# Moving the second normalisation, the amplitude weights and the path weights of an adaLN transformer layer into the attention's steps, and three batches' sines ahead of the fourth's

## The chip, the cores and the metric

The kernel runs on one core of a Trainium2 chip. The metric is the device time in microseconds of one execution of the whole program; lower is better. TensorE, VectorE (DVE), ScalarE (ACT), GpSimd (POOL) and SyncE (SP, which issues the DMAs) run side by side and are ordered by semaphores alone.

## The reference

Two layers are applied to x of shape (4, 512, 256). Layer 0, where the change lies, is an attention of 16 heads of 128 with an ALiBi mask and then a feed-forward part:

```python
h = _layernorm(x) * (1 + ca) + sa
x = x + ga * attention(h)                      # 16 heads
h = _layernorm(x) * (1 + cb) + sb              # the second normalisation
amp = sigmoid(h @ amp_w + amp_b)
ph = tanh(h @ ph_w + ph_b) * pi
h = (cos(ph) + sin(ph)) * amp
for l in range(2):
    e = h @ ent_w[l] + ent_b[l]
    h = _layer_norm(h + e @ ent_pw[l] + ent_pb[l], ln3_g[l], ln3_b[l])
    t = einsum('bsd,pdf->pbsf', h, path_w[l]) + path_b[l][:, None, None, :]
    mod = cos(phase[l]) + sin(phase[l])
    h = _layer_norm(h + sum(t * mod[:, None, None, :], axis=0), ln4_g[l], ln4_b[l])
x = x + gb * h
```

ca, sa, ga, cb, sb and gb are columns of silu(c) @ wmod, one set for each batch. Layer 1, with one attention head and a gated feed-forward part whose weights come from a table of 16 values, is not touched.

## The kernel before, in words

All matmuls that carry precision are made of three float16 products: each operand is split into a high and a low part, and `split3` (L99) multiplies hi x hi, hi x lo and lo x hi. The high parts are ScalarE's, the low parts VectorE's or GpSimd's.

**The attention** (first block, L598 to L1160) is written out in 64 steps, one for each batch and head, n = 16 b + head, by `run_steps`, with two steps more that only drain. Each engine has a `step` function, and the order inside it is the order on that engine. In step n TensorE makes head n's scores, the next head's q and k, a piece of the values, the output projection of head n-2 and the context of head n-1. VectorE masks the scores (L959), makes the context's low part (L964), the inverse of the sums (L968, L972), q's and k's low parts (L888, L893), and decodes a part of layer 1's table weights (L929, L938). ScalarE takes the exponentials (L788) and the high parts. GpSimd makes the mask of the next head (L693), multiplies by the inverses (L707) and makes the low parts of the probabilities (L713). SP issues four transposing DMAs a step (L662); they turn the probabilities for the context. In steps 0 to 11 the weights of later head groups are split as well (`chunk_hi`, `chunk_lo`, L412).

**The first normalisation** of batches 1 to 3 is spread over the steps by tables (`STAT_AT`, `COMBINE_AT`, `SCALE_AT`, `PIECE_AT`): VectorE's statistics of a tile (L444), six small instructions that combine four tiles, the power on GpSimd (L453) in the same step, ScalarE's scaling (L475), and four pieces, each with two transposes on TensorE, two instructions on ScalarE and a low part of 128x256 on GpSimd (L500). Batch 1 has its statistics and its combination in step 0, batch 2 combines in step 16 and batch 3 in step 32. In steps 2 to 5 of batches 1 to 3 GpSimd adds the last batch's output to x, a tile a step (L736), and in the first of them, a boundary step, VectorE reads two output banks (L941).

**Other work in the steps.** In step 12 SP loads the phase and ln4 rows, spread to all partitions, and the amplitude and phase weights `amph`. In step 56 (`NSTEP - 8`) it loads layer 0's two entangling weights, `entwT` and `entpw`, 1 MB each, ahead of the step's transposes (L655, L656).

**The preparation** (second block, L1292 on) begins after a barrier at 608.85 us. It makes what the stages need:
- the second normalisation `ln1` of all four batches, in two pairs (statistics L270, inverse L300, scaling L278, transposes L326, modulation L287, high part L316, low part L308);
- `amph_hi` (ScalarE, L1373) and `amph_lo` (VectorE, L1632); the sine of the phases, spread over 128 partitions (L1376), and the products of the path weights with it on GpSimd (L1330, L1334);
- z(b), 24 matmuls of 512 columns for each batch (L99), followed by sigmoid and tanh on ScalarE (L1387, `z_act`) and a wrap of the angle (L1392);
- four stage weights W(i): even ones as matmuls of `entwT` and `entpw` (L1513), odd ones as matmuls of the two path products with a scaled identity (L1517, four for each of two halves), each with an identity added (L1519). ScalarE copies and centres them (L1402, L1406) and makes the high parts;
- four bias rows (`stage_row`, L1539 on TensorE; `bias_row`, L1417 to L1421 on ScalarE; L1652, L1656 on VectorE);
- after all of these the sines (`sine` L1439, `sine_times` L1674, `sine_hi` L1445, and the low parts L1338 and L1679).

TensorE's order is W(0), turns of batches 0 and 1, z(0), turns of 2 and 3, z(1), W(1), row 0, z(2), W(2), row 1, z(3), W(3), row 2, row 3.

**The stages** are 16 units, u = 4 stage + batch, of 32 matmuls of 256 columns (L1581). Each is followed by statistics on VectorE (L1693), the power on GpSimd (L1356), high and low parts (L1461, L1707) and two transposing DMAs, which unit u + 4 waits for; in the last stage by the gated addition to x (L1715). Behind them comes layer 1.

## Time and profile before

| | us |
|---|---|
| median of 3 runs | 1031.08 |
| lowest and highest of them | 1025.94, 1031.86 |
| the profiled execution's own time | 1016.11 |
| its span, first to last instruction | 1014.3 |
| attention, up to the barrier | 608.85 |
| preparation, up to the stages' first matmul | 82.48 |
| the sixteen stage units | 74.77 |
| everything behind them | 248.2 |

The span of the profiled execution and the 1.8 us around it make up its own time. A row of a timeline gives the start, the duration, the engine, the line and what is written and read; in square brackets stands how long the engine was idle ahead of it and what ended that. PE is TensorE, and PEclk its granted clock, 1.00 being 2.4 GHz and 0.50 1.2 GHz. SPq is SyncE's queue.

### The profile page before, as it was taken

How to read it: one execution, taken by the hardware profiler on the slowest of the kernel's cores; microseconds unless marked ns; L12 is line 12 of the kernel's file. 1: busy time of each engine (PE TensorE's matmuls, PEld its weight loads, DVE VectorE, ACT ScalarE, POOL GpSimd, SP SyncE). 2: the span in 40 equal slices, each digit the busy share in tenths (PEclk: the TensorE clock that was granted, in tenths of full speed). 3: DMA queues.
4: the chain of work that ended last, by engine and by line, in shares of the span. 5: the costliest groups of instructions: out<-in, count | busy, mean ns of one | idle time of the engine just before them, and what ended most of it. 6: DMA issues, size and time to landing. Idle time of an engine off the chain costs nothing. (4 is left out here: it accounts for less than half of the span.)

```text
span 1014.3 us, 17118 instructions
## 1 busy us (share of the span) xinstructions
PE 919.0 (91%) x5577; PEld 537.0 (53%) x5577; DVE 758.4 (75%) x1799; ACT 591.8 (58%) x1375; POOL 649.4 (64%) x790
## 2 busy tenths in 40 slices
PE   7999999999999999999998948897994979969998
PEld 5655555555555556555555525454452545634555
DVE  6878998988899888888887889418779745584222
ACT  4788777788777777777776724555330444424221
POOL 2678888999888999888987833406524413555231
PEclk9999999999999999999999987898996899989999
DMA  9556564344444443533455423001860000000001
GB/s 346 149 122 136 138 145 75 67 75 79 79 79 79 79 76 76 79 76 74 78 121 108 79 52 146 1 1 12 169 136 2 1 0 1 0 21 1 22 21 41
DMA packets 206198, 77.11 MB, mean 76 GB/s; under 512 B 198659, under 2 KB 198821, under 8 KB 205094
## 3 DMA queue, kind: packets, MB, share of 16 engines
q1 hardware_dynamic: 206118, 76.12, 34.4%
q8 instruction: 40, 0.66, 0.3%
q14 instruction: 40, 0.33, 0.1%
HBM read 25.74 MB, written 2.11 MB: 27 GB/s over the span
## 5 line engine op out<-in xcount | busy, mean ns | idle before, releaser
L713 POOL TENSOR_TENSOR parts<-prob,parts 128x512 f16<-128x512 f32 (+3 forms) x256 | 247.5, 986 | 14.1 <-ACT parts L779 4.1
L707 POOL TENSOR_SCALAR prob<-prob,sinv 128x512 f32<-128x512 f32 (+3 forms) x256 | 158.5, 619 | 76.3 <-DVE sinv L968 58.0
L788 ACT ACTIVATE prob<-prob,smin 128x512 f32<-128x512 f32 (+3 forms) x256 | 140.5, 550 | 53.8 <-DVE smin L959 53.8
L779 ACT ACTIVATE parts<-prob 128x512 f16<-128x512 f32 (+3 forms) x256 | 120.1, 469 | 59.7 <-POOL prob L707 49.2
L959 DVE CUSTOM_DVE_ANT_0 prob<-bank,alibi 128x512 f32<-128x512 f32 (+3 forms) x256 | 111.1, 486 | 16.1 <-PE bank L99 10.0
L1156 PE MATMUL bank<-turned,v_hi 128*128 128x128 f16 (+3 forms) x512 | 103.2, 301 | 10.6 <-DMA turned<-parts 10.4
L99 PE MATMUL bank<-hT_hi,wqk_hi 128*128 128x512 f16 x256 | 97.7, 382 | 0.4 <-DVE hT_lo L500 0.2
L99 PE MATMUL bank<-hT_lo,wqk_hi 128*128 128x512 f16 x256 | 97.5, 381 | 0.0
L99 PE MATMUL bank<-hT_hi,wqk_lo 128*128 128x512 f16 x256 | 97.5, 381 | 0.0
L888 DVE SCALAR_TENSOR_TENSOR q_lo<-bank,bcol,q_hi 128x512 f16<-128x512 f32 x64 | 47.9, 748 | 47.5 <-ACT q_hi L756 47.2
L929 DVE TENSOR_SCALAR onehot<-idx,entry,lutb 128x1072 f16<-128x1072 f16 x120 | 82.4, 728 | 0.1
L1141 PE MATMUL bank<-wo_hi,ctx_hi 128*128 128x256 f16 x256 | 70.4, 275 | 9.4 <-DVE ctx_lo L964 6.1
L99 PE MATMUL bank<-k_hi,q_hi 128*128 128x512 f16 (+3 forms) x256 | 73.7, 301 | 4.2 <-DVE q_lo L888 3.9
L1156 PE MATMUL bank<-turned,v_lo 128*128 128x128 f16 (+3 forms) x256 | 77.3, 302 | 0.0
L99 PE MATMUL bank<-k_lo,q_hi 128*128 128x512 f16 (+3 forms) x256 | 76.8, 300 | 0.0
L99 PE MATMUL bank<-k_hi,q_lo 128*128 128x512 f16 (+3 forms) x256 | 73.5, 300 | 0.0
L1141 PE MATMUL bank<-wo_hi,ctx_lo 128*128 128x256 f16 x256 | 70.4, 275 | 0.0
L1141 PE MATMUL bank<-wo_lo,ctx_hi 128*128 128x256 f16 x256 | 70.4, 275 | 0.0
L693 POOL TENSOR_TENSOR alibi<-dist,slopes 128x512 f32<-128x512 f32 x64 | 66.4, 1038 | 0.1
L771 ACT ACTIVATE ctx_hi<-bank,bcol 128x512 f16<-128x512 f32 x64 | 43.7, 683 | 32.5 <-PE bank L1156 32.0
L1964 POOL TENSOR_TENSOR mT_lo<-prod,mT_hi 128x512 f32 (+3 forms) x24 | 27.8, 1158 | 50.8 <-ACT mT_hi L1985 50.8
L1156 PEld LDWEIGHTS bank<-turned,v_hi 128*128 128x128 f16 x512 | 45.4, 98 | 27.5 <-DMA turned<-parts 15.4
(282 smaller groups left out, 2418.4 us busy)
## 6 DMA issues: line engine op xcount, KB each, us to landing
stage<-in_wqk SPq DMA_DIRECT2D x8, 512.0 KB, 4.1
turned<-parts SPq DMA_TRANSPOSE x256, 2.8
idx<-in_idx SPq DMA_DIRECT2D x1, 2144.0 KB, 14.2
stage<-in_wv SPq DMA_DIRECT2D x4, 512.0 KB, 6.1
stage<-in_wo SPq DMA_DIRECT2D x4, 512.0 KB, 4.1
gate<-gate_rows SPq DMA_DIRECT2D x4, 512.0 KB, 4.4
entwT<-in_entwT SPq DMA_DIRECT2D x2, 1024.0 KB, 7.3
entpw<-in_entpw SPq DMA_DIRECT2D x2, 1024.0 KB, 9.6
```

What stands on the lines that cost most here:

```text
L99: ins = pe.matmul(out, a, b, start=(i == 0), stop=(i == len(terms) - 1), **kw)
L693: g.tensor_tensor(alibi[slot][:], dist[:], slopes[:, ds(head, 1)].broadcast_to([P, S]), ALU.mult).then_inc(s_alibi, 1)
L707: g.tensor_scalar(part, part, sinv[:, t:t + 1], PS, ALU.mult, ALU.mult).then_inc(s_norm, 1)
L713: g.tensor_tensor(prob_part(1, t), prob[:, SOFF[t]:SOFF[t] + (t + 1) * P], prob_part(0, t), ALU.subtract).then_inc(s_plo0, 1)
L771: act.activation(ctx_hi[:], ctx_bank[:, :], ACT.Identity, bias=bcol[:, ds(2 * H + out_h, 1)]).then_inc(s_chi, 1)
L779: act.activation(prob_part(0, t), prob[:, SOFF[t]:SOFF[t] + (t + 1) * P], ACT.Copy).then_inc(s_phi0, 1)
L788: act.activation(part, part, ACT.Exp, bias=smin[:, t:t + 1], scale=-1.0, accum_out=ssum[:, t:t + 1]).then_inc(s_exp, 1)
L888: v.scalar_tensor_tensor(q_lo[:], q_bank[:, :], bcol[:, ds(head, 1)], q_hi[:], ALU.add, ALU.subtract).then_inc(s_qlo, 1)
L929: v.tensor_scalar(out, idx16[:, r * DCHUNK:(r + 1) * DCHUNK], entry[:, ds(m, 1)], lutb[:, 1 + part, ds(m, 1)], ALU.is_equal, ALU.mult).the ...
L959: v.tensor_tensor_reduce(prob[:, SOFF[t]:SOFF[t] + w], score_out[t], alibi[r % 2][:, S - w:S], 1.0 / (WS * WS), 3e38, ALU.add, ALU.min, sm ...
L1141: ins = pe.matmul(oa[t // 2][:, (t % 2) * D:(t % 2 + 1) * D], ch[:, t * P:(t + 1) * P], wh[:, out_h, :], start=(out_first and t % 2 == 0 a ...
L1156: ins = pe.matmul(ctx_bank[:, j * P:512], vp[:, slot, j, col:col + HD], turned_part(part, j), start=(j == 3 and i == 0), stop=(j == 0 and ...
```

## The change

The tables of normalisations get three more entries, `NORMS` 4 to 6: the second normalisation of batches 0 to 2 runs in the attention's steps like the first, its pieces in steps 31 to 34, 43 to 46 and 59 to 62, and takes its columns from `norm_cols`. The statistics are taken two tiles a step, and the entries of batches 2 and 3 start in steps 8 and 17. The modulation and the halves work as before, but wait until x is final (`s_xadd`) and until the batch's keys and values are made (`s_kmm`, `s_vmm`), since they write over the batch's `hT`.

The sine of the phases is taken at the start on four partitions and goes through DRAM (`sine_rows`). The path weights are loaded in steps 12 and 13, the spread sine rows, the ln4 rows and `amph` in 14, 15 and 16. GpSimd multiplies the path weights by the sines in the steps of `PATH_AT`, adds the two products, and adds the identity; so W(1) and W(3) lie finished in SBUF, and TensorE no longer makes them. The high part of the amplitude weights is made in step 36, the low part in step 49. `entwT` and `entpw` of layer 0 are loaded in halves in steps 61 and 62, and their place is now that of the value weights.

In the preparation only batch 3 is normalised, VectorE instead of ScalarE centres the weights and wraps the angle (two instructions of 128x1024 for a batch instead of ScalarE's absolute value), the bias rows of a layer share one bank, and all four engines have new orders. z(3) uses other banks than z(0) to z(2). The gate products of GpSimd (L1344, L1348) stand ahead of the sines' low parts.

```diff
-    for nb in (2, 3):
-        first = 16 * nb - 20
-        STAT_AT.update({first + i: (nb, (i,)) for i in range(4)})
-        COMBINE_AT[first + 4] = nb
-        SCALE_AT.update({first + 5 + i: (nb, (i,)) for i in range(4)})
-        PIECE_AT.update({first + 9 + i: (nb, i) for i in range(4)})
+    NORMS = ((0, 0), (0, 1), (0, 2), (0, 3), (1, 0), (1, 1), (1, 2))
+    NORM_FIRST = {2: 8, 3: 17, 4: 26, 5: 38, 6: 54}
+    for seq, first in NORM_FIRST.items():
+        STAT_AT.update({first + i: (seq, (2 * i, 2 * i + 1)) for i in range(2)})
+        COMBINE_AT[first + 2] = seq
+        SCALE_AT.update({first + 3 + i: (seq, (2 * i, 2 * i + 1)) for i in range(2)})
+        PIECE_AT.update({first + 5 + i: (seq, i) for i in range(4)})
+    PATH_AT = {17: (0, "product", 0, 0), 26: (0, "product", 0, 1), 27: (0, "product", 1, 0), 28: (0, "product", 1, 1),
+               29: (0, "sum", 0), 30: (0, "sum", 1), 38: (1, "product", 0, 0), 39: (1, "product", 0, 1),
+               40: (1, "product", 1, 0), 41: (1, "product", 1, 1), 42: (1, "sum", 0), 47: (1, "sum", 1),
+               48: (0, "identity"), 49: (1, "identity")}
+    AMPH_HI_AT, AMPH_LO_AT = 36, 49
...
@@ attention, sync engine
             sp.dma_start(cT[:], A["cT"]).then_inc(s_c, 16)
+            sp.dma_start(phase4[:], A["rows"][:, R_PHASE * D:(R_PHASE + LE * PWN) * D].rearrange(
+                "o (r d) -> (o r) d", d=D)).then_inc(s_phin, 16)
...
                 if n == 0:
                     sp.wait_ge(s_modp, 3)
+                    sp.wait_ge(s_ph, 5)
+                    sp.dma_start(sine_rows, turn4[:]).then_inc(s_phout, 16)
+                    sp.wait_ge(s_phout, 16)
...
                 if n == 12:
                     sp.wait_ge(s_modp, len(MOD_GROUPS))
-                    for r0, rn in ((R_PHASE, 4), (R_LN4G, 2)):
...
-                if n == NSTEP - 8:
-                    sp.wait_ge(s_wlo, len(chunks))
-                    sp.wait_ge(s_nlo, piece_done(B - 1, 3))
...
-                    sp.dma_start(entwT[0][:], A["entwT"][:, 0]).then_inc(s_ent[0], 16)
-                    sp.dma_start(entpw[0][:], A["entpw"][:, 0]).then_inc(s_ent[0], 16)
+                if 12 <= n < 12 + LE:
+                    sp.dma_start(path[:, n - 12], A["path"][:, n - 12]).then_inc(s_path, 16)
...
+                if n in (61, 62):
+                    sp.wait_ge(s_vmm, VALUE_UNITS)
+                    part = slice((n - 61) * EC // 2, (n - 60) * EC // 2)
+                    sp.dma_start(entwT[0][:, part, :], A["entwT"][:, 0, part, :]).then_inc(s_ent[0], 16)
+                    sp.dma_start(entpw[0][:, part, :], A["entpw"][:, 0, part, :]).then_inc(s_ent[0], 16)
@@ attention, GpSimd
+                if n in PATH_AT:
+                    l, what, *at = PATH_AT[n]
+                    if what == "product":
+                        p_, c = at
...
+                        piece = path[:, l, p_, c, :]
+                        g.tensor_tensor(piece, piece, rows[:, l * PWN + p_, :], ALU.mult).then_inc(s_pathm, 1)
...
@@ attention, ScalarE
+            act.preload_act_table(ACT.Sin)
+            act.wait_ge(s_ph, 3)
+            act.activation(turn4[:], turn4[:], ACT.Sin, scale=-TWO_PI).then_inc(s_ph, 1)
+            act.preload_act_table(ACT.Exp)
...
+                if n == AMPH_HI_AT:
+                    act.wait_ge(s_amph, 16)
+                    act.wait_ge(s_pathm, 6)
+                    act.activation(amph_hi[:], amph[:], ACT.Copy, scale=WS).then_inc(s_ahi, 1)
@@ attention, VectorE
+                if n == AMPH_LO_AT:
+                    v.wait_ge(s_ahi, 1)
+                    v.wait_ge(s_pathm, 12)
+                    for w in range(2):
+                        v.scalar_tensor_tensor(amph_lo[:, w].rearrange("p k d -> p (k d)"),
...
@@ preparation, ScalarE
+            weight(1)
+            weight(3)
+            z_act(0)
+            for c in range(KT):
+                act.wait_ge(s_ltq, c + 1)
+                act.activation(hT_hi[:, c, last_tokens], tq1[:, c, :], ACT.Copy).then_inc(s_lhi, 1)
+            weight(0)
+            z_act(1)
+            weight_hi(1)
+            weight_hi(3)
+            weight_hi(0)
+            z_act(2)
+            bias_row(0)
+            bias_row(1)
+            act.preload_act_table(ACT.Sin)
             sine(0)
-            for b in range(1, B):
-                sine(b)
-                sine_hi(b - 1)
-            sine_hi(B - 1)
+            sine(1)
+            sine_hi(0)
+            sine(2)
+            sine_hi(1)
+            act.preload_act_table(ACT.Sigmoid)
+            z_act(3)
+            act.preload_act_table(ACT.Sin)
+            sine_hi(2)
+            weight(2)
+            weight_hi(2)
+            sine(3)
+            bias_row(2)
+            bias_row(3)
+            sine_hi(3)
@@ preparation, TensorE
+                pe.wait_ge(s_wc, weight_done(i))
+                pe.wait_ge(s_browm, 2)
+                if i % 2:
+                    pe.wait_ge(s_rf, i)
...
+            z(0)
...
             stage_w(0)
-            ln1.tensor(pe, 0)
-            pe.wait_ge(s_alo, 1)
-            z(0)
-            ln1.tensor(pe, 1)
             z(1)
-            stage_w(1)
-            pe.wait_ge(s_path, 32)
-            stage_row(0)
             z(2)
-            stage_w(2)
+            stage_row(0)
             stage_row(1)
             z(3)
-            stage_w(3)
+            stage_w(2)
             stage_row(2)
             stage_row(3)
@@ preparation, VectorE
+            def wrap(b):
...
+                v.tensor_scalar(wrapped[:], th, 0.75, -2.0, ALU.is_gt, ALU.mult).then_inc(s_wrap, 1)
+                v.wait_ge(s_wrap, 2 * b + 1)
+                v.scalar_tensor_tensor(th, wrapped[:], 0.25, th, ALU.add, ALU.add).then_inc(s_wrap, 1)
...
+            sine_times(0)
+            sine_times(1)
+            sine_lo(0)
+            sine_times(2)
+            sine_lo(1)
+            sine_lo(2)
+            wrap(3)
+            weight_centre(2)
+            weight_lo(2)
+            row_mean(2)
+            row_lo(2)
+            row_mean(3)
+            row_lo(3)
+            sine_times(3)
+            sine_lo(3)
```


## Rows read from the trace of the kernel before

**Rows 1.** The page: busy time of each engine, and TensorE's granted clock over 40 slices.

```profile
PE 919.0 (91%) x5577; PEld 537.0 (53%) x5577; DVE 758.4 (75%) x1799; ACT 591.8 (58%) x1375; POOL 649.4 (64%) x790
...
PEclk9999999999999999999999987898996899989999
```

**Rows 2.** The windows view of seven steps of the attention: stretch, us, busy times, clock.

```profile
core 0: us, PE busy (x) PEld busy (x) DVE busy (x) ACT busy (x) POOL busy (x), PEclk, DMA share, GB/s
263.00:271.50 8.50, 8.50 (x56) 5.07 (x55) 7.49 (x19) 6.28 (x16) 7.36 (x10) 1.00 0.41 79
202.00:210.50 8.50, 8.50 (x57) 5.07 (x55) 7.47 (x19) 6.83 (x17) 7.39 (x10) 1.00 0.40 78
219.20:227.90 8.70, 8.70 (x58) 5.31 (x57) 7.47 (x19) 7.04 (x18) 8.01 (x11) 1.00 0.39 75
175.10:184.60 9.50, 9.50 (x65) 5.79 (x63) 9.44 (x24) 6.28 (x16) 7.34 (x10) 1.00 0.43 84
113.20:122.40 9.20, 9.20 (x63) 5.68 (x62) 9.19 (x20) 7.42 (x18) 8.03 (x10) 1.00 0.60 136
192.90:202.00 9.10, 7.73 (x47) 4.30 (x46) 8.43 (x21) 6.77 (x17) 8.11 (x11) 1.00 0.40 62
531.20:542.80 11.60, 10.08 (x64) 5.49 (x63) 7.35 (x19) 6.16 (x16) 7.11 (x10) 1.00 0.84 179
```

**Rows 3.** The groups view, shapes apart, and one instruction of VectorE's timeline.

```profile
L736 POOL TENSOR_TENSOR x<-x,osum 128x256 f32<-128x256 f32 x12 | 8.7, 727 | 0.0
...
L500 POOL TENSOR_TENSOR hT_lo<-tq,hT_hi 128x256 f16<-128x256 f32 x12 | 8.0, 670 | 0.0
...
L444 DVE BATCH_NORM_STATS2 stats<-x 128x6 f32<-128x256 f32 x16 | 6.0, 406 | 2.3 <-DMA x<-in_x 2.3
...
L453 POOL TENSOR_TENSOR rstd<-vareps,mhalf 128x4 f32<-128x4 f32 x4 | 5.0, 1259 | 5.2 <-DVE vareps L349 5.2
...
619.23 1.22 DVE L1632 SCALAR_TENSOR_TENSOR amph_lo<-amph,amph_hi 128x1024 f16<-128x1024 f32 x1
```

**Rows 4.** The timeline: SP loads layer 0's weights, and ScalarE a step later.

```profile
527.33 0.45 SPq L655 DMA_DIRECT2D entwT<-in_entwT  x1
...
538.03 0.63 ACT L779 ACTIVATE parts<-prob 128x512 f16<-128x512 f32 x1 [3.85 <-DMA turned<-parts]
```

**Rows 5.** The windows view after the attention, columns as in rows 2.

```profile
608.85:691.33 82.48, 65.13 (x280) 37.58 (x281) 43.18 (x100) 46.05 (x89) 22.92 (x21) 0.85 0.12 45
691.33:766.10 74.77, 72.22 (x512) 40.14 (x512) 60.51 (x170) 24.20 (x56) 35.95 (x42) 0.95 0.55 108
731.45:766.10 34.65, 34.59 (x256) 19.60 (x256) 28.25 (x87) 11.40 (x27) 9.46 (x10) 1.00 0.58 116
653.68:658.87 5.19, 5.19 (x25) 2.46 (x25) 0.55 (x2) 3.34 (x7) 0.00 (x0) 1.00 0.00 0
644.40:650.30 5.90, 5.89 (x16) 4.06 (x17) 3.04 (x3) 0.98 (x5) 2.58 (x2) 0.50 0.01 3
```

**Rows 6.** TensorE's timeline after the attention: start, us, and the idle time before.

```profile
658.87 3.62 PE L1513 MATMUL bank<-entpw,entwT 128*128 128x256 f32 x16
...
675.68 3.61 PE L1539 MATMUL bank<-entpw,cols 128*1 128x256 f32 x16
...
681.64 1.02 PE L1539 MATMUL bank<-wst,cols 128*1 128x256 f32 x4
691.36 0.37 PE L1581 MATMUL bank<-wst_hi,hT_hi 128*128 128x256 f16 x1 [8.69 <-issue]
...
711.89 0.40 PE L1581 MATMUL bank<-wst_hi,fT_hi 128*128 128x256 f16 x1 [1.73 <-DMA fT_lo<-xn_lo]
```

**Rows 7.** ScalarE's timeline ahead of the stages.

```profile
682.97 0.37 ACT L1417 ACTIVATE wrow<-bank 1x256 f32<-1x256 f32 x1 [0.54 <-DVE brow_lo L1656]
...
684.61 1.28 ACT L1435 ACT_TABLE_LOAD   x1
685.91 2.19 ACT L1439 ACTIVATE tanh<-tanh,quarter_turn 128x1024 f32<-128x1024 f32 x2
```

More of the change, by code:

```diff
@@ L1609, in _ @@
         def _(v):
-            ln1.free_slots(v)
-            v.sem_inc(s_act2, 4)
+            tiles = slice(LASTB * TB, B * TB)
+            for t in range(TB):
+                v.bn_stats(stats[:, LASTB * TB + t, :], x[:, LASTB * TB + t, :]).then_inc(s_lstat, 1)
+            v.wait_ge(s_lstat, TB)
+            combine_stats(v, s_lstat, LASTB, TB, EPS).then_inc(s_lvar, 1)
             for i in range(2):
@@ L1631, in _ @@
[L1631 to L1640 removed]
+            v.wait_ge(s_lrstd, 1)
@@ L1641, in weight_mean, with weight_centre @@
+            for t in range(TB):
+                i = LASTB * TB + t
+                v.tensor_scalar(xq1[:, t, :], x[:, i, :], mean[:, i:i + 1], rstd[:, i:i + 1], ALU.subtract, ALU.mult
+                                ).then_inc(s_lxn, 1)
+            def weight_centre(i):
+                n = W_ORDER.index(i)
+                v.wait_ge(s_wf, KT * (n + 1))
                 v.tensor_scalar(wmean[:, i, :], wsum[:, i, :], -1.0 / D, None, ALU.mult).then_inc(s_wmean, 1)
+                v.wait_ge(s_wmean, n + 1)
+                for c in range(KT):
+                    v.tensor_scalar(wst[i][:, c, :], wst[i][:, c, :], wmean[:, i, c:c + 1], None, ALU.add
+                                    ).then_inc(s_wc, 1)
```

404 lines of the change are left out of this document (216 added, 188 removed).

## The prediction

> **What bounds the kernel now.** The page comes first: TensorE is busy 91% of the span, and in the slices of the attention its granted clock is full; behind the attention it falls for the first time [rows 1]. So there are two regimes, and the windows view prices both. A plain step of the attention (263.0 to 271.5) takes 8.5 us and TensorE is busy for all of it, VectorE for 7.5, ScalarE 6.3, GpSimd 7.3 [rows 2]. TensorE is the bound there, GpSimd and VectorE have about 1 us of room each, and a micro-second of TensorE's costs a micro-second. The stretch from 608.85 (the attention's barrier) to 691.33 (first matmul of the stages) is the preparation: 82.5 us, of which TensorE is busy 65.1 at a mean clock of 0.85 [rows 5]. The last wait in it is 8.69 us long and ends at the first stage [rows 6]: ScalarE still made bias rows, loaded the sine's table and took the sines in that time [rows 7]. The sixteen stage units after it take 74.8 us, but the last eight only 34.65, that is 4.33 each [rows 5].
>
> **What the change removes, and the new preparation.** All from 608.85 as zero. Gone from here are the normalisation of three batches, the amplitude weights' split, the path products, and with the added path weights the matmuls of W(1) and W(3). Batch 0 can thus be multiplied at once. The terms:
>
> z of one batch takes 5.2 us at full clock (653.68 to 658.87) [rows 5]. After a pause the clock is at half: one restart stayed there for 5.9 us (644.40 to 650.30) [rows 5]. The other restarts in my rows don't say how long, so I take 4.5, bounds 0 to 5.9; half of it is lost: 2.2. z(0) then ends at 7.4. Batch 3's statistics, scaling and inverse on VectorE and GpSimd (four 0.41 statistics, the 1.26 power, four scalings alike) need some 5 and lie beside it [rows 3]. Its eight transposes take 1.0. W(0) is two groups of sixteen matmuls of 3.6 [rows 6], 7.4 with the overlap: 15.8. z(1) and z(2), 5.2 each: 26.2. Row 0 (3.6 and 0.6 [rows 6], 4.1 overlapped): 30.3. Row 1 now shares a bank with row 0, so it waits for ScalarE's copy, 0.6, and takes 2.0: 32.9.
>
> From there ScalarE leads, since its order puts three batches' sines ahead of batch 3. Bias row 1 takes 1.6 (682.97 to 684.61), a table load 1.3, a sine 1.1 [rows 7]. So: bias row 34.5, load 35.8, two sines 38.0, split of batch 0 39.3, sine 40.4, split 41.6, load 42.9, z's four activations of batch 3 45.4, load 46.7, split of batch 2 47.8, and W(2) copied 48.6. VectorE then wraps batch 3: two instructions of 128x1024, the nearest of which took 1.22 [rows 3], and centres W(2), 0.9: 51.5. TensorE ended z(3) and W(2) at 45.7, so it stands idle for 5.8 us: this is the new wait. Row 2 starts at a half clock: 5.1 and 2.2 lost, 58.8. Row 3 waits for the copy (0.6) and takes 2.0: 61.4. The stages begin there. I bound this start by 57 (no clock lost, wrap cheaper) and 66 (both restarts 5.9 us cold, ScalarE 2 us late).
>
> A check from the other side: 21 us less than 82.5. Idle time falls from 17.4 to some 6.5, W(1) and W(3) had eight path matmuls and their idents each, and three batches' transposes go; with those and less cold time the 21 is filled.
>
> A rule of the Trainium skill speaks against this order. Measured first: the table load at 684.61 takes 1.28, and the next activation starts at 685.91 [rows 7], so a switch costs 1.3. ScalarE: Activation LUTs, What ACT_TABLE_LOAD costs, says that every switch to another set also costs a drain of about 1.38 us, 2.66 in all. By that rule the three switches in the chain would cost 4.1 us more, and it is a rival below.
>
> **The stages.** Before, the first unit began cold after 8.69 us idle, and the fifth waited 1.73 us for the transposes of the first [rows 6]; the first eight took 40.1, 5.5 more than the last eight [rows 5]. Now TensorE comes from row 3 with its clock up. VectorE's last sine ends about 65.7, when the first unit's matmuls are just done (61.4 and 4.3), and GpSimd has the gate rows behind it already. I take sixteen times 4.33 and 0.9 of waits: 70.2. The stages end at 131.6 where they ended at 157.3: **25.6 gained**, bounds 19 and 30.
>
> **What it costs in the attention.** Three more normalisations, twelve products, sums and four identity adds go in.
> - Twelve more transposed pieces: a step with one takes 8.7 against 8.5 [rows 2]. Four lie in steps where TensorE isn't full. 2.0, bounds 1.6 and 2.4.
> - Combining the statistics: the step 175.1 to 184.6 takes 9.5, 1.0 over a plain one [rows 2]. There are four such steps (19, 28, 40, 56) where there were two, and one at step 10. Steps 8 to 11 are VectorE's (9.2 of 9.2 busy, 113.2 to 122.4), so there it costs VectorE's whole excess, 9.4 less 7.5. 4.0 less 2.0 and 1.9: 3.9.
> - Statistics of two tiles a step, 0.81 [rows 3]: in full in steps 8 and 9 and in the boundary step 18 (already 9.1, 192.9 to 202.0 [rows 2]), 2.2; elsewhere inside VectorE's room of 1.0.
> - GpSimd's products, sums and halves at 0.73 and 0.67 [rows 3]: one to a step. The step 202.0 to 210.5 holds an addition of 0.73 and is 8.5 [rows 2]: nothing. Steps 28 and 40 hold a product beside the power (1.26): 0.3 each, bounds 0 and 0.7. Without that cover each product costs its 0.73.
> - The amplitude weights' high part on ScalarE at the end of step 36, a 1.1 instruction like a sine [rows 7]: 0.3, bounds 0 and 1.1. The low part on VectorE at step 49, 1.2 [rows 3], stands ahead of the context's low part and of the sums' inverses, which GpSimd and the output matmuls wait for: 0.7, bounds 0.2 and 1.2.
> - DMAs. SP issued layer 0's two weights, 2 MB, ahead of step 56's transposes, and ScalarE then waited 3.85 for a transpose [rows 4]; that step took 11.6, 3.1 over [rows 2], with time lost at TensorE's clock too. Now 1 MB goes ahead of each of steps 61 and 62. I take 0.6 for each: 1.2 less 3.1 is -1.9, bounds -3.1 and +3.1. The path, row and amplitude loads go out one to a step in 12 to 16; 1.3 MB went together in step 12 with no row of a stall beside it: 0, bound 1.5.
> - The start: one small DMA more ahead of x, an issue like the 0.45 [rows 4]. The phases' sine with its two table loads lies in ScalarE's idle time before the first weights land. 0.5, bounds 0.4 and 3. SP's wait for the sine rows' way out ends before step 0's first transpose.
>
> Sum: 2.0 + 3.9 + 2.2 + 0.6 + 0.3 + 0.7 - 1.9 + 0.5 = **8.3 lost**, bounds 4 and 17. Net 17.3 gained. The profiled execution took 1016.1 (span 1014.3), so the sum stands against that: 998.8. It lies 1.5% under the median of the runs, 1031.1; I take the difference over as it is: 1013.8.
>
> **Rivals.**
> - GpSimd becomes the attention's bound. It gets 12 x 0.67, 12 x 0.73, four halves of that and three powers with their products (1.46): 22.7 us [rows 3]. For it: it is busy 7.3 of 8.5, and what is idle may be the latency between its instructions. If 22 of it came through, 1013.8 would become 1035.8, slower than before; it turns slower from 17.3 of the 22.7. Against it: the steps 202.0 and 219.2, with one such instruction more, follow TensorE [rows 2].
> - The loads stall steps 61 and 62 as they did step 57, 3.1 each instead of 0.6: 1018.8. For it: the stall is plain in rows 4. Against it: half the bytes at a time.
> - The stages keep their 74.8 us, VectorE being still late with the last sines: 1018.4. Against it: its own work of 28.3 in 34.65 [rows 5] leaves it room to catch up.
> - The table switches at the page's price: 1017.9. The row of this trace is against it.
> - The change doesn't do what it says, the norms in the steps holding up the next batch's projections: their pieces come steps ahead, so little speaks for it.
>
> **How the numbers follow.** My forecast 0.62; GpSimd's rival 0.05; the loads 0.14; the stages 0.12; the switches 0.02; the rest 0.05. All but the first rival lie under 1020.8, which is 1% under the median, about what a measurement of this kernel can tell from no change. Since the terms of the attention can add up to 9 more, faster 0.82, same 0.14, slower 0.04. The range: the favourable bounds of half the terms give 1004, the loads and the attention's upper bounds together 1025.
>
> **What would show it.** Right: the first stage matmul about 61 us behind the barrier; one idle of 5 to 6 us ahead of row 2 and a half clock after it; eight units of 4.3 from the start; steps of 8.7 with pieces and 9.5 with a combine; steps 61 and 62 under 9.5. Wrong: plain product steps (26, 27, 39) over 8.7, an attention that ends more than 12 us later, or a ScalarE that pauses over 0.3 us behind a table load.

## The result, and the profile after

| | us |
|---|---|
| median after, 4 runs | 994.14 (991.84 to 995.11) |
| median before, 4 runs beside it | 1028.51 (1024.27 to 1031.86) |
| ratio | 0.9665 [0.9618, 0.9711] |
| profiled execution, before and after | 1016.11 and 991.84 (spans 1014.3 and 990.1) |
| forecast | 1013.8, range 1004 to 1025 |

The change is faster, by 34.4 us where 17.3 were forecast, and outside the range. Part of the 34.4 is luck: 89 later executions of the kernel before have a median of 1023.2 (experiment 1), and against that the gain is 29.0. The ratios here leave out executions over 1.5% above the fastest of their kernel; medians and ranges count all. The page of the changed kernel, its lines answering to [rows 1]:

```profile
PE 908.8 (92%) x5553; PEld 530.8 (54%) x5553; DVE 751.7 (76%) x1799; ACT 597.0 (60%) x1396; POOL 648.3 (65%) x809
...
PEclk9899999999999999999999998989996989989999
```

TensorE is busy 10.2 us less, and the slices behind the attention hold fewer places under 9. The windows of seven steps of the attention (columns as in rows 2; each window, there too, runs from VectorE's first masking of a step to that of the next): one with a piece, one with a product, a combine (step 28), a combine where VectorE was full (10), the step of the amplitude's low part (49), a boundary with statistics (18), and the step that the load had stalled (57):

```profile
239.90:248.60 8.70, 8.70 (x58) 5.27 (x56) 7.48 (x19) 7.04 (x18) 8.17 (x11) 1.00 0.39 75
266.00:274.50 8.50, 8.50 (x56) 5.08 (x55) 8.12 (x21) 6.28 (x16) 7.77 (x10) 1.00 0.41 79
282.90:292.40 9.50, 9.50 (x64) 5.75 (x63) 9.47 (x25) 6.28 (x16) 8.97 (x13) 1.00 0.43 84
125.20:135.50 10.30, 8.82 (x57) 5.03 (x56) 10.27 (x26) 7.71 (x18) 9.30 (x12) 1.00 0.82 149
466.60:477.00 10.40, 9.64 (x64) 5.58 (x63) 9.43 (x21) 6.16 (x16) 7.98 (x12) 1.00 0.47 89
195.30:205.00 9.70, 8.55 (x55) 4.90 (x54) 9.52 (x22) 6.27 (x16) 9.17 (x13) 1.00 0.35 68
539.80:548.10 8.30, 8.05 (x52) 4.59 (x51) 7.33 (x20) 6.92 (x18) 7.46 (x10) 1.00 0.35 65
```

8.7, 8.5 and 9.5 are as forecast. But the 9.5 of a combine is VectorE's time, not TensorE's: TensorE is busy for all of it, with 64 matmuls where the step of 8.5 has 56. From its own first score matmul to that of the next step, TensorE takes 8.45 in step 16 of the kernel before (a combine, 9.5 in rows 2) and 8.45 and 8.62 in steps 28 and 29 of the changed one:

```profile
174.14:182.59 8.45, 8.45 (x55) 5.04 (x54) 7.43 (x22) 6.28 (x16) 6.29 (x9) 1.00 0.40 79
```

```profile
281.89:290.34 8.45, 8.45 (x55) 5.04 (x54) 8.42 (x24) 6.28 (x16) 7.92 (x12) 1.00 0.41 79
290.34:298.96 8.62, 8.62 (x55) 4.95 (x54) 7.65 (x19) 5.73 (x15) 8.09 (x12) 1.00 0.48 78
```

Steps 10 and 49 are the dear ones, 10.3 and 10.4, with TensorE idle for 1.5 and 0.8 of them; the load's step is 8.3 where it was 11.6 [rows 2], 8.9 where it was 10.6 by TensorE's own steps.

Then the preparation, the stages, their second half and the half-clock stretch in the preparation, against [rows 5]:

```profile
613.96:675.85 61.89, 56.09 (x233) 28.69 (x233) 31.88 (x66) 34.39 (x68) 12.57 (x14) 0.87 0.12 43
675.85:745.04 69.19, 69.19 (x513) 39.19 (x512) 54.74 (x168) 23.40 (x57) 27.38 (x32) 1.00 0.61 117
710.45:745.04 34.59, 34.59 (x257) 19.55 (x256) 28.92 (x88) 11.12 (x27) 9.46 (x10) 1.00 0.60 114
663.70:670.50 6.80, 4.53 (x11) 1.37 (x12) 3.03 (x7) 1.86 (x3) 0.00 (x0) 0.50 0.00 0
```

The first stage begins 61.9 behind the barrier (613.96), and the stages take 69.2 at full clock throughout, twice their second half of 34.6. TensorE's timeline has the one new wait, against [rows 6]:

```profile
661.12 0.38 PE L1604 MATMUL bank<-ident 128*128 128x128 f32 x2
665.97 5.86 PE L1627 MATMUL bank<-entpw,cols 128*1 128x256 f32 x16 [4.46 <-DVE wst L1728]
671.75 0.59 PE L1627 MATMUL bank<-brows,ident 6*1 6x256 f32 x2
672.27 1.02 PE L1627 MATMUL bank<-wst,cols 128*1 128x256 f32 x4
673.94 1.02 PE L1627 MATMUL bank<-brows,ident 6*1 6x256 f32 x4 [0.65 <-ACT wrow L1498]
674.89 1.02 PE L1627 MATMUL bank<-path,cols 128*1 128x256 f32 x4
675.85 0.28 PE L1676 MATMUL bank<-wst_hi,hT_hi 128*128 128x256 f16 x1
```

It stood idle 4.46 for the centred weights, then ran 16 matmuls of row 2 in 5.86 where the full clock takes 3.6 [rows 6]; ahead of the stages there is no wait. ScalarE's timeline, against [rows 7]:

```profile
649.35 1.28 ACT L1528 ACT_TABLE_LOAD   x1
650.65 2.00 ACT L1506 ACTIVATE tanh<-tanh 128x1024 f32<-128x1024 f32 x2
...
654.55 1.32 ACT L1512 ACTIVATE hT_hi<-sigm 128x512 f16<-128x512 f32 x2
655.88 1.28 ACT L1534 ACT_TABLE_LOAD   x1
657.18 1.27 ACT L1472 ACTIVATE sigm<-bank,cols 128x512 f32<-128x512 f32 x2
658.33 1.27 ACT L1472 ACTIVATE tanh<-bank,cols 128x512 f32<-128x512 f32 x2
659.62 1.28 ACT L1536 ACT_TABLE_LOAD   x1
660.91 1.15 ACT L1512 ACTIVATE hT_hi<-sigm 128x512 f16<-128x512 f32 x2
```

Each table load is 1.28, the last two begin 0.01 to 0.02 behind the end of the activation ahead, and the next activation starts 0.01 to 0.02 behind the load's end. The Trainium skill (ScalarE: Activation LUTs, What ACT_TABLE_LOAD costs) has 2.66 for a switch, with a drain of 1.38 in it. All three switches here take 1.3, so the measurement decides against it.

What the two profiles do not hold: they differ by 24.2 us of span and the medians by 34.4. That gap of 10 is the question of the experiments.

### The profile page after: what moved, and what is told of

Read it like the earlier page. It is cut to its first block and busy times, and to the rows that moved or that the text cites. A ratio compares the mean times of both kernels' runs of the same rounds, so it can differ in the third digit from the quotient of the medians.

```text
span 990.1 us, 17150 instructions
## 1 busy us (share of the span) xinstructions
PE 908.8 (92%) x5553; PEld 530.8 (54%) x5553; DVE 751.7 (76%) x1799; ACT 597.0 (60%) x1396; POOL 648.3 (65%) x809
## 5 line engine op out<-in xcount | busy, mean ns | idle before, releaser
L761 POOL TENSOR_SCALAR prob<-prob,sinv 128x512 f32<-128x512 f32 (+3 forms) x256 | 154.7, 604 | 66.5 <-DVE sinv L1063 46.2
L846 ACT ACTIVATE ctx_hi<-bank,bcol 128x512 f16<-128x512 f32 x64 | 43.5, 679 | 26.6 <-PE bank L1251 25.6
L1251 PEld LDWEIGHTS bank<-turned,v_hi 128*128 128x128 f16 x512 | 45.8, 98 | 23.8 <-DMA turned<-parts 11.6
```

The lines of the kernel that those rows point to most:

```text
L761: g.tensor_scalar(part, part, sinv[:, t:t + 1], PS, ALU.mult, ALU.mult).then_inc(s_norm, 1)
L846: act.activation(ctx_hi[:], ctx_bank[:, :], ACT.Identity, bias=bcol[:, ds(2 * H + out_h, 1)]).then_inc(s_chi, 1)
L1251: ins = pe.matmul(ctx_bank[:, j * P:512], vp[:, slot, j, col:col + HD], turned_part(part, j), start=(j == 3 and i == 0), stop=(j == 0 and ...
```

## The experiments

**1. The kernel before again.** Nothing edited.

> The kernel before, unchanged, for the part of the result that the two profiles don't hold: they differ by 24.2 us of span (1014.3 against 990.1), the medians by 34.4 (1028.5 against 994.1). Theory 1 (executions of this kernel differ on the chip, and its profiled one was a short one): the median stays at 1024 to 1031, single times cover 10 us or more, and the longer ones show a lower granted clock than 0.959; a profile of a longer one then shows where: stretches at half clock behind idle stretches of TensorE, those of the preparation (8.7 us idle) and of the attention's step 56 (2 MB load) first. Rival (the profiled execution has less overhead than the timed ones, whatever the kernel): the profile comes out at 1016 again while the timed ones lie at 1028, with the same granted clock in both.

12 executions and the 23 beside them took 1015.6 to 1032.3 and 1013.0 to 1039.1. The first theory holds: short and long executions are one population, and the granted clock tells them apart. With those that ran beside the later experiments there are 89 executions of it: median 1023.15, and by clock

```
granted clock     executions   median us
0.959 to 0.962         8        1015.8
0.954 to 0.958        25        1017.1
0.949 to 0.953        16        1022.8
0.943 to 0.948        22        1025.9
0.936 to 0.942        18        1031.0
```

A straight line through them gives 0.81 us of span for each us of clock not granted (span times 1 less clock), correlation 0.97. So the first profile (0.959) was among the shortest, and the four runs in the table of the result (1024.3 to 1031.9, their clock not on record) all lie above the median. This execution had 0.949 and 1021.8. The windows of its stages, and of the half-clock stretch in them:

```profile
692.52:775.60 83.08, 82.56 (x512) 43.05 (x512) 59.59 (x170) 24.17 (x56) 35.95 (x42) 0.82 0.48 97
685.30:722.80 37.50, 30.28 (x127) 13.59 (x128) 21.58 (x44) 15.22 (x27) 18.78 (x21) 0.50 0.18 36
```

The stages took 83.1 for 74.8 in the first profile [rows 5], and TensorE was at half clock (1.2 of 2.4 GHz) for 37.5 us. It had stood idle ahead of them, as in [rows 6], but from the start at 692.5 to 740 it worked without a pause, and the half clock lasted until 722.8.

**2. The load in halves, in the kernel before.**

```diff
-                if n == NSTEP - 8:
+                if n in (61, 62):
...
-                    sp.dma_start(entwT[0][:], A["entwT"][:, 0]).then_inc(s_ent[0], 16)
+                    part = slice((n - 61) * EC // 2, (n - 60) * EC // 2)
+                    sp.dma_start(entwT[0][:, part, :], A["entwT"][:, 0, part, :]).then_inc(s_ent[0], 16)
```

> The kernel before with the 2 MB load of layer 0's entangling weights issued in halves in steps 61 and 62, nothing else. Theory: step 57, whose matmuls wait behind that load (11.6 us where its neighbours take 8.5 to 8.7), comes out at 8.5, steps 61 and 62 stay under 9.5, and the kernel gains 3.1 us. If the load is also what lengthens the other executions of the kernel before, the gain on the median is 10 us or more. Rival: each half stalls its own step by 1.5 us or more, and the gain is under 1 us.

1020.7 against 1022.8, ratio 1.002 [0.998, 1.006]: nothing. The windows of steps 57 and 62:

```profile
532.00:541.30 9.30, 8.64 (x56) 4.95 (x54) 7.42 (x18) 6.27 (x16) 7.22 (x10) 1.00 0.60 72
575.90:585.60 9.70, 8.05 (x51) 4.23 (x49) 7.34 (x19) 5.79 (x15) 7.32 (x10) 1.00 1.11 214
```

2.3 were gained at step 57; 1.4 came back in step 62 and 0.6 in step 59. Times went from 1016 to 1029.5 as before, so the load is not what spreads them. The changed kernel has the same halves and step 62 at 8.3 in five traces; experiment 3, where as here no pieces run in steps 59 to 62, has 9.8. Why the pieces should matter to a half's stall is not settled.

**3. The changed kernel without the second normalisation of batches 0 to 2**, and **4. without most of GpSimd's products and sums.** The first leaves the three normalisations out, so these batches go on with the first one's result. The second keeps every instruction but shrinks it to one column (the sums like the products shown), so the path weights stay all but unmultiplied.

```diff
-    NORM_FIRST = {2: 8, 3: 17, 4: 26, 5: 38, 6: 54}
+    NORM_FIRST = {2: 8, 3: 17}
```

```diff
-                        g.tensor_tensor(piece, piece, rows[:, l * PWN + p_, :], ALU.mult).then_inc(s_pathm, 1)
+                        g.tensor_tensor(piece[:, 0:1], piece[:, 0:1], rows[:, l * PWN + p_, 0:1], ALU.mult).then_inc(s_pathm, 1)
```

> The changed kernel without the second normalisation of batches 0 to 2 in the attention (5 x 3 steps of statistics, combine, scaling and pieces left out, so layer 1 of the feed-forward reads the older normalisation of these batches). The prediction gave those units 8.1 us (pieces 2.0, combines 3.9, statistics 2.2). Theory from the two traces: pieces 0.2 and combines about 0.9 each show, two tiles of statistics nothing, so the attention ends 5 to 6 us earlier and the kernel takes 988 to 989. Rival (the units refill idle time that the steps have anyway; the lengthening is in other places): under 2 us, 992 or more.

> The changed kernel with GpSimd's twelve products and sums of path weights shrunk to one column each (the rest of the path weights stays unmultiplied). Theory (GpSimd has room in these steps): within 1 us of the changed kernel, 993 to 995. Rival (its 0.6 us that the prediction counted, and delays of the probabilities' second parts behind them): 2 us or more are gained, in steps 17, 26 to 30 and 38 to 42.

992.3 and 992.3: 1.8 us less each, with ranges that overlap the changed kernel's. For the products 1.8 falls between the theory's 1 at most and the rival's 2 or more; the steps that the rival named are 0.4 us shorter together by TensorE's time, so GpSimd as a bound is out. For the normalisations it is the rival: VectorE's windows of steps 28, 40 and 56 fall from 9.5 to 8.5 without their combines, but TensorE takes 8.45 in each of them with or without, and from the third step on the attention takes 541.3 us against 541.3 on the average of five traces that have them. Without the normalisations step 62 reads

```profile
579.10:588.90 9.80, 8.07 (x51) 4.22 (x49) 7.34 (x19) 5.79 (x15) 7.32 (x10) 1.00 1.17 211
```

with TensorE idle for 1.7 us of it and the DMA engines full, and steps 43, 45 and 59 grow to 9.3 to 9.6 too. The attention waits at other places when its steps are shorter.

**5. TensorE kept at work ahead of the stages, in the kernel before.** 72 matmuls whose result is overwritten.

```diff
             pe.wait_ge(s_act2, 4 + 4 * B)
+            warm(72, amph_hi[:, 0, 0, :])
...
+            def warm(n, weights):
+                for _ in range(n):
+                    pe.matmul(bank[0][:, 0:D], weights[:, 0:P], weights, start=True, stop=True)
```

> The kernel before with 72 extra matmuls (128x256, 16 bit, 0.107 us each at full clock, 7.7 us in all, results overwritten) in the 8.7 us in which TensorE stands idle ahead of the first stage; nothing moves and nothing ends earlier. Theory: behind that idle stretch TensorE runs at half clock for 10.2 us in one profiled execution and for 37.5 us in another, and this is why executions of the kernel before run from 1013 to 1039 us. With TensorE kept at work the stages begin at full clock, their 74.8 to 83.1 us become 70 to 73 in every execution, the granted clock is 0.960 or more, the median falls by 5 to 10 us, and single times cover under 8 us. Rival (the drops come in the stages whatever stands ahead of them, or the spread is elsewhere): median and spread as before, or later by some us because the extra matmuls end late.

1023.0 against 1023.6, ratio 0.998 [0.994, 1.002], times from 1016.8 to 1034.9. The windows: from the last rows to the first stage, the stages, and a half-clock stretch in them.

```profile
684.00:696.30 12.30, 11.69 (x88) 7.80 (x87) 5.40 (x11) 9.39 (x17) 1.77 (x2) 1.00 0.00 0
696.31:774.05 77.74, 75.20 (x512) 40.91 (x512) 60.59 (x170) 24.25 (x56) 35.99 (x42) 0.91 0.54 104
716.90:730.50 13.60, 13.60 (x59) 6.07 (x58) 6.50 (x21) 4.02 (x11) 4.79 (x6) 0.50 0.66 131
```

The stages did start at full clock. But TensorE ended its first four units 1.5 us sooner, stood idle 2.54 us for transposed parts (1.73 in [rows 6]), and 13.6 us at half clock followed. The theory as put missed: the drop had moved behind the next wait.

**6. An idle stretch put into the changed kernel.** Six subtractions on GpSimd behind the last row, and the first stage waits for them.

```diff
+            g.wait_ge(s_rmm, 4)
+            for i in range(6):
+                g.wait_ge(s_gap, i)
+                g.tensor_tensor(xq1[:, 0:2, :], xq1[:, 2:4, :], xq1[:, 2:4, :], ALU.subtract).then_inc(s_gap, 1)
...
+                        pe.wait_ge(s_gap, 6)
```

> The changed kernel with an idle stretch of TensorE put back ahead of the first stage: GpSimd makes six needless subtractions of 128x512 (1.4 us each, one behind the other, 8.3 us) once the last row is finished, and the first stage waits for them; all other work is unchanged. Theory (an idle stretch there costs its length and a half-clock stretch of a length that differs from execution to execution): stages 8 us later and no longer 69.2 us but 71 to 84, the kernel at 1004 to 1016 with single times over 8 us apart, granted clock under 0.965. Rival (it costs its own length alone): 1002, within 4 us in all executions, stages at 69 to 71.

1007.7 (1003.0 to 1011.9), clock 0.953 to 0.966. The windows of the stages and of the half-clock stretch:

```profile
689.96:760.61 70.65, 70.65 (x512) 39.66 (x512) 52.11 (x163) 20.87 (x51) 26.26 (x31) 0.98 0.59 114
679.60:693.30 13.70, 3.34 (x15) 1.65 (x16) 2.76 (x4) 1.47 (x3) 7.80 (x7) 0.50 0.00 1
```

TensorE stood idle 11.8 us, longer than meant; behind the last matmul of the attention the stages began 10.6 later than in the changed kernel, and took 1.5 longer. The median is 13.6 up, and single times are 8.9 apart against 3.3: first theory.

**7. Extra matmuls in three idle stretches of the changed kernel**, and **8. the sines late.**

```diff
             stage_w(2)
+            warm(38, amph_hi[:, 0, 0, :])
             stage_row(2)
...
+            pe.wait_ge(s_xm, TB)
+            warm(84, wst_hi[:, 3, 0, :])
             ln2.tensor(pe, 0)
+            warm(30, wst_hi[:, 3, 0, :])
```

```diff
             bias_row(1)
+            z_act(3)
             act.preload_act_table(ACT.Sin)
...
             sine_hi(1)
-            act.preload_act_table(ACT.Sigmoid)
-            z_act(3)
-            act.preload_act_table(ACT.Sin)
             sine_hi(2)
```

> A candidate for a faster kernel, and the same theory used the other way: the changed kernel with extra matmuls in three idle stretches of TensorE, 38 (4.1 us) in the 4.5 us ahead of row 2, 84 (9.0 us) in the 9.7 us behind the stages, 30 (3.2 us) in the 3.7 us ahead of layer 1's projections. Theory: the rows run at full clock (22 of them in 5 us for 7.3), and so do the transposes and projections (now half clock for 17.1 to 20.5 us from 749 on), so 5 to 8 us are gained: 986 to 989. Rival (TensorE falls to half clock there regardless, and the extra matmuls then take twice their time and delay what follows): 994 or more.

> The changed kernel with one part undone: the sines of batches 0 to 2 follow batch 3's amplitude and phase, with one table load fewer in each direction. Theory: ScalarE reaches W(2)'s sums and roundings no earlier than now, since the same sines stand before them, and z(3)'s activation no longer waits for them; the two table loads of 1.28 us are saved, so the first stage starts within 2 us of 62 behind the barrier and the kernel is within 2 us of the changed one. Rival (batch 3's activation in between would hold up the first two batches' sines, on which the vector work of the first stages hangs): first stage at 66 or later, a longer idle stretch ahead of it, 999 or more.

The extra matmuls: 994.3, but from 989.4 to 999.7. The windows: both rows, the stages, a half-clock stretch in them, and layer 1's first projections.

```profile
664.41:672.11 7.70, 7.05 (x31) 2.17 (x32) 1.44 (x4) 2.96 (x7) 0.00 (x0) 1.00 0.01 2
672.05:748.87 76.82, 75.22 (x514) 40.98 (x514) 54.96 (x168) 23.40 (x57) 27.38 (x32) 0.91 0.58 105
710.10:723.70 13.60, 13.60 (x58) 6.06 (x58) 6.28 (x22) 3.00 (x8) 1.37 (x3) 0.50 0.51 96
767.30:783.10 15.80, 15.80 (x100) 9.59 (x99) 12.14 (x35) 7.30 (x12) 8.28 (x5) 1.00 0.00 0
```

Rows and projections ran at full clock, as the theory has it; the stages once waited 1.60 us for a transposed part (idle ahead of the ninth unit, while layer 1's weights were loading) and ran at half clock for 13.6 us behind it; at 76.8 for 69.2 they ate the gain. Late sines: 992.5, stages again 69.19, the first of them 67.2 behind the attention's last matmul against 67.8. The order of the sines, from which the prediction worked out its idle stretch, is worth nothing: TensorE idles 6.8 instead of 4.5 ahead of row 2, since the sines still stand before W(2) on ScalarE, and what z(3) gains there nobody waits for.

**9. Both idle stretches of before, by the load in pieces**, **10. that load alone**, **11. the low part late**, **12. the best of these together.**

```diff
-            sp.dma_start(wq1[:], A["wqkv1"]).then_inc(s_wq1, 16)
-            sp.dma_start(wo1[:], A["wout1"]).then_inc(s_wq1, 16)
...
+            for u in range(3 * B - 1):
+                turn(u)
+                if u >= B - 1:
+                    dst, src_, c, j = pieces[u - B + 1]
+                    sp.dma_start(dst[:, c, j * D:(j + 1) * D], src_[:, c, j * D:(j + 1) * D]).then_inc(s_wq1, 16)
```

```diff
-                if n == AMPH_LO_AT:
...
+                if n in (AMPH_LO_AT, AMPH_LO_AT + 3):
+                    w = (n - AMPH_LO_AT) // 3
...
                 if n in STAT_AT:
```

> The kernel before with the 72 extra matmuls and with layer 1's 1 MB of projection weights loaded in eight pieces of 128 KB between the transposing DMAs of the stages, where they stood in one block ahead of the ninth. What stands open: the extra matmuls alone left the median where it was, and their profile showed the stages begin at full clock, then an idle stretch of 2.5 us (waiting for transposed parts) and 13.7 us at half clock behind it. Theory (any idle stretch of TensorE in these 80 us, at either place, brings a half-clock stretch of a length that differs by execution; filling one only uncovers the other): with both gone the stages take 69 to 71 us, the granted clock is 0.955 to 0.965, the median falls to 1012 to 1018 and the longest time stays under 1024. Rival (the drops come whatever TensorE waits for): median 1020 or more, single times 15 us apart.

> The changed kernel with only that load in eight pieces. Its profiled execution shows no idle stretch in the stages, so the piecewise load can only guard the others: theory, 991 to 994 with single times within 4 us; rival (the pieces delay the transposing DMAs between which they stand), a stall of 1 us or more in the stages and 995 or more.

> The changed kernel with VectorE's two second parts of amplitude weights moved from one place (step 49, ahead of the context's second part) to the end of steps 49 and 52, one each. Theory: in all traces of the changed kernel step 49 takes 10.4 us for 8.5, since TensorE's output matmuls wait for the context's second part behind these 2 instructions; at the step's end they run beside the softmax and cost 0.5 or less each, so 1 to 2 us are gained (992 to 993) and step 49 comes out at 8.5 to 9.1. Rival (VectorE's time is owed at any place of a step, as in the combine's steps, 1 us for each): steps 49 and 52 at 9.4, nothing gained.

> The changed kernel with all three edits: extra matmuls in three idle stretches, the piecewise load, the second parts late. The extra matmuls alone gave 989 to 1000, their profile having shown a stall of 1.6 us for a transposed part and 13.7 us at half clock behind it, in the stages, and full clock behind the stages. Theory: without that stall 984 to 989 (4 to 6 us from clock kept behind the stages, 2 to 3 at the rows, 1 to 2 in step 49), granted clock 0.98. Rival (TensorE kept busy longer is throttled at another place in its stead): half-clock stretches inside busy stretches, 992 or more.

The pieces in before: 1019.9 (1016.0 to 1031.8), a miss; TensorE idled 2.56 ahead of the fifth unit as with the block, so that wait isn't the load's. By the trace it is VectorE's, which began the first unit's statistics only behind the last sines' parts. In the changed kernel they cost nothing (992.9). The low part late: 989.65 (988.9 to 995.4). In steps 49 and 52:

```profile
464.80:473.60 8.80, 8.80 (x61) 5.31 (x59) 8.72 (x19) 6.28 (x16) 8.27 (x12) 1.00 0.41 77
491.40:500.60 9.20, 8.59 (x56) 4.91 (x55) 8.31 (x20) 6.28 (x16) 7.85 (x11) 1.00 0.66 73
```

8.8 and 9.2 for 10.4 and 8.8: 1.2 of the 2.0 come back. The rest of its lead is luck: its span is 3.3 shorter than that of experiment 10 (987.1 and 990.4), and 3.2 of that lie behind the stages, where the two kernels are the same and the half clock lasted 17.1 us for 20.5 and 3.4. All three together: **986.19** (983.14 to 987.13), ratio to before 0.967 [0.963, 0.971] beside 0.975 [0.970, 0.979] of the pieces alone, against the same executions of before. Its longest run is shorter than the changed kernel's shortest. Rows, stages and what follows them:

```profile
663.00:671.14 8.14, 7.27 (x33) 2.11 (x31) 1.89 (x6) 3.24 (x7) 0.00 (x0) 1.00 0.01 2
671.14:740.33 69.19, 69.19 (x514) 39.27 (x514) 54.74 (x168) 23.51 (x57) 27.38 (x32) 1.00 0.62 117
740.33:800.00 59.67, 53.49 (x352) 35.59 (x353) 46.78 (x110) 22.57 (x34) 23.83 (x19) 0.97 0.00 1
```

The last window holds the transposes and projections, at 0.97 where the changed kernel is at half clock for 17.1 us from 749 on.

**13. Both idle stretches of before filled by matmuls**, and three more profiled executions of it unchanged.

```diff
                 else:
+                    if u == B:
+                        pe.wait_ge(s_xh, TB)
+                        pe.wait_ge(s_xl, TB)
+                        warm(20, wst_hi[:, 0, 0, :])
                     pe.wait_ge(s_fT[b], 32 * st)
```

> The kernel before with the 72 extra matmuls ahead of the stages and 20 more (2.1 us) ahead of the fifth stage unit, behind the reads of its banks, where the last two variants stood idle for 2.5 us whatever the loads did. Theory (the half-clock stretches in the stages, whose length differs by execution, come from TensorE's idle stretches of 1.5 us and more there, and they are what sets executions of before apart): no half-clock stretch in the stages, which take 70 to 72 us; median 1013 to 1017, longest time under 1022. Rival (clock is lost elsewhere in the slow executions, ahead of the preparation or in the attention): median 1019 or more, longest time 1028 or more, though the profile's stages are at full clock.

> One more profiled execution of the kernel before. Theory: whatever its span above 1011, the excess is found as half-clock stretches between 590 and 790 us, first in the stages (10.2 us in the first profile, 37.5 in the second), at half a us of excess for each us of them. Rival: the excess is in the attention's steps, from stalls.

> As the look before this one: excess over 1011 us equals half the length of the half-clock stretches between 590 and 790 us, less some 25 us that every execution has.

> A third look at the kernel before, with the same expectations as the first: half-clock stretches in the preparation and the stages carry the excess of its span, or the steps of the attention do.

**1013.3 (1012.5 to 1016.1)** in 12 executions, where the kernel before took 1013.5 to 1031.7 in 17 beside them: ratio 0.994 [0.992, 0.996]. The granted clock is 0.964 or 0.965 in every one. Nothing was computed sooner; TensorE was only not let rest in two places. Its stages:

```profile
691.99:763.85 71.86, 71.55 (x532) 41.06 (x532) 60.40 (x170) 24.28 (x56) 36.04 (x42) 1.00 0.57 113
```

The windows of the stages in the three further profiles (spans 1022.3, 1016.7, 1022.8) and the half-clock stretch of each:

```profile
692.32:777.14 84.82, 84.28 (x512) 43.58 (x512) 59.65 (x170) 24.16 (x56) 35.96 (x42) 0.80 0.47 95
692.32:726.50 34.18, 34.18 (x143) 15.34 (x144) 19.65 (x47) 8.96 (x20) 18.85 (x23) 0.50 0.20 39
```

```profile
692.11:770.29 78.18, 77.52 (x512) 41.62 (x512) 59.45 (x170) 24.13 (x56) 35.94 (x42) 0.88 0.51 103
687.00:710.90 23.90, 18.79 (x79) 8.54 (x80) 16.90 (x30) 10.96 (x19) 15.97 (x18) 0.50 0.06 11
```

```profile
696.42:777.64 81.22, 79.75 (x512) 42.28 (x512) 60.60 (x170) 24.14 (x56) 35.90 (x42) 0.85 0.49 100
716.90:737.40 20.50, 20.50 (x87) 9.19 (x86) 10.09 (x32) 6.12 (x16) 7.19 (x9) 0.50 0.67 151
```

Over b_fill's 71.9 these stages take 13.0, 6.3 and 9.4 more; over its span of 1011.2 the executions take 11.1, 5.5 and 11.6 more. The third also reached its stages 4.4 us later (step 57 took 12.7 for 11.6). The three expectations hold about: half of the half-clock time between 590 and 790 us, less the excess over 1011, gives 27, 27 and 21 for the 25 expected, and what differs lies mostly in the stages. In the first of the three 143 matmuls in a row, 34.2 us without an idle moment, ran at half clock.

## Why the prediction was wrong

The excess is 19.7 us (1013.8 less 994.1), in two parts.

**12.7 us: "I take the difference over as it is".** The sum was made against the profiled execution (1016.1), and the 15.0 by which the median of the runs lay higher was added back unexplained; the changed kernel's profiled run lies only 2.3 under its median. The 15.0 was for the most part a cost that the change removes, and for the rest chance. Between executions such differences go with the granted clock (experiment 1), and filling two idle stretches of TensorE removes it from the kernel before (experiment 13): 1013.3, every execution within 4 us. Those are the two of [rows 6], and the changed kernel has neither. Some 8 of the 15.0 are the luck of the first three runs (1031.1, where 89 executions have 1023.2), the other 7 what a usual execution loses over the profiled one. From the 1023.2 the same sum would have given 1005.9, still 11.7 too much. So the term "The stages" was right for the profiled execution, 4.6 to be gained and 5.6 measured, and too small for the kernel: five profiles of before have 74.8 to 84.8, 80.4 on average, and the changed kernel 69.2, which is 11.2 gained.

**7.0 us: profile against profile**, 998.8 by the sum, 991.8 measured (6.9 by this table, the rest is rounding):

| term | predicted | measured |
|---|---|---|
| preparation, barrier to first stage | 61.4 | 61.9 |
| stages | 70.2 | 69.2 |
| attention | +8.3 | +5.1 |
| behind the stages | 0 | -3.2 |

- **The preparation** came out term by term: z(0) ended at 8.0 for 7.4, W(0) at 16.2 for 15.8, z(2) 26.6 for 26.2, row 0 30.7 for 30.3, batch 3's activations 45.6 for 45.4, row 2 began at 52.0 for 51.5. TensorE idled 4.5 for 5.8. That is closer than the working deserves: its own terms give 45.5 and not 45.7 for TensorE's end, and 48.6 with two instructions of 1.22 and 0.9 behind it make 51.9. In the trace VectorE's two took 0.68 and 1.23.
- **Behind the stages** nothing is gained, and the 3.2 are luck: 245.0 and 248.2 both appear in traces of either kernel (before 245.1 to 248.2, changed 245.0 to 248.4), with 17.1 us at half clock behind the stages in the shorter ones, 20.5 and 3.4 more later on in the others.
- **The attention's** 5.1 is one pair of traces. Step for step, on the average of five traces of it changed against eight unchanged, it is 2.0. The third column goes by VectorE's windows as the forecast did, the fourth by TensorE's own steps:

| term | predicted | VectorE's windows | TensorE's steps |
|---|---|---|---|
| combines, five for two | 3.9 | 3.1 | 1.8 |
| statistics, steps 8 and 9; boundaries 18 and 54 | 2.2 | 0.1; 1.6 | 0.1; 0.7 |
| amplitude weights, high part; low part (steps 49, 50) | 1.0 | 0.2; 2.2 | 0.2; 2.2 |
| products (steps 26, 27, 39) | 0.6 | -0.3 | -0.3 |
| layer 0's loads, steps 57, 61, 62 | -1.9 | -3.3 | -2.1 |
| pieces and all other steps | 2.0 | 1.5 | 0.7 |
| steps that idle for transposed parts (15, 20 to 22, 24, 43 to 45, 47, 52, 59) | none | -3.2 | -1.5 |
| start | 0.5 | 0.2 | 0.2 |

TensorE is the bound of these steps, so its column is the one that counts. The combines were the term most mis-sized, because a window of VectorE's was read as TensorE's time. TensorE's 1.8 are 1.7 in step 10, where VectorE was full; steps 19, 28, 40 and 56 take it 8.5 each, as a plain step does. The statistics took 0.8 for 2.2. The low part was dearer, 2.2 for 0.7: its two instructions took 2.19 where [rows 3] have 1.22 for the same elements in one, all of it ahead of the context's low part (experiment 11 gives 1.2 back); why they took longer no run shows. And a term was missing: stalls of about 1 us for transposed parts, which become rarer as steps grow. Experiment 3 shows that trade. By TensorE's steps it saves 0.9 in step 54, 0.9 in 47, 0.7 in 61, 0.4 in 41 and 0.2 in each of five steps with pieces, and 0.6, 0.9, 0.6 and 1.4 return in steps 43, 45, 59 and 62. Why the stalls fall where they do is not settled.

Two readings of the clock were wrong too, though no term hung on them. The granted clock does fall within the attention, in its last slice, when TensorE is half idle:

```profile
583.20:608.60 25.40, 12.02 (x75) 6.88 (x73) 21.33 (x39) 6.53 (x16) 8.93 (x11) 0.81 0.27 52
```

And step 57 lost no time at the clock: its row in [rows 2] has 1.00, and the 0.84 behind it is the DMA engines' share.

Of the rivals, GpSimd's bound is refuted by steps 26, 27 and 39 at 8.5 and by experiment 4; the Trainium skill's price of a switch by the rows of ScalarE; the stages keeping 74.8 by 69.2; the loads by steps 61 and 62 at 8.6 and 8.3, though each of experiments 2 and 3 has step 62 at 9.7 or 9.8. That the order of the sines sets the idle stretch was only half right (experiment 8). The range failed because its ends came from the terms alone; nothing in it stood for the 15.0.

## What to carry to other kernels

When a kernel's profiled execution is shorter than its median, find what the others do differently before adding the difference to a forecast: compare granted clocks run by run, and spans against them. In the stages an idle stretch of TensorE cost its own length and then a half-clock stretch whose length differed from execution to execution, so look at the waits that are left, also of 1.5 us; filling one may only uncover the next, and both have to go at once. Overwritten matmuls in such waits made the kernel before 9 us faster on the median and the changed one, with two smaller edits, 7 to 8 us. And when a step is timed, time it on the engine that bounds it: a combine's step is 9.5 by VectorE's windows and 8.45 by TensorE's.

## What the hardware showed that was not expected

- TensorE ran at half clock for 34.2 us of back-to-back matmuls (first of the three further profiles), after 8.7 us idle; in the first profile the same idle stretch was followed by 3.4 us of it at work.
- An idle stretch of 1.37 to 2.56 us inside the stages, ended by a transposing DMA, was followed by 3.4 to 20.5 us at half clock in each of six traces (before, its third further profile, experiments 2, 5, 7 and 9). The Trainium skill (TensorE: Matmul & The Clock Gate, HAM oscillation — how this bites in real kernels) describes waits for a DMA after which TensorE is throttled again, and these traces agree. The 8.7 us ahead of the stages is not such a wait.
- The length of an idle stretch does not decide alone. In the attention of the changed kernel one of 1.69 us (step 50), and behind its stages ones of 1.92 and 2.63 us, were followed by full clock; the 0.65 ahead of row 3 was too. What sets them apart no run here shows.
- Executions of one kernel between 1013 and 1039 us follow the granted clock: 0.81 us of span for each us not granted, correlation 0.97.
